# Mixture-of-experts stage: token rows turned through a DRAM scratch and a VectorE transpose instead of by TensorE

**Profiler page.** How to read it: one execution, slowest core, us unless ns; L and a number is a source line. 1 busy time by engine, 2 the same in 40 slices (tenths; PEclk the granted TensorE clock), 3 DMA queues, 4 the chain that set the end, 5 groups by cost and what they waited for, 6 DMA issues and landing times.

```text
span 5446.3 us, 145597 instructions
## 1 busy us (share of the span) xinstructions
PE 5252.5 (96%) x39044; PEld 4768.5 (88%) x39045; DVE 2214.4 (41%) x5351; ACT 1915.2 (35%) x3902; POOL 3204.7 (59%) x2320
## 2 busy tenths in 40 slices
PE   7999999999779999999999999999999999999998
PEld 6888888888569999999999999999999999999997
DVE  6888888888722222222222222222222222222222
ACT  3333333333123333333333333333333333333332
POOL 4787878787645555555555555555555555555554
PEclk9999999999889999999999999999999999999999
DMA  2111111111045555555555555555555555555555
GB/s 85 37 37 37 37 37 39 43 41 33 25 121 108 111 111 107 122 112 106 121 110 110 107 123 110 111 108 119 112 111 108 124 110 109 109 121 110 109 109 106
DMA packets 258357, 504.73 MB, mean 93 GB/s; under 512 B 118402, under 2 KB 118659, under 8 KB 249412
## 3 DMA queue, kind: packets, MB, share of 16 engines
q0 software_dynamic: 138640, 287.15, 29.4%
q1 hardware_dynamic: 119476, 214.36, 12.0%
HBM read 319.88 MB, written 181.48 MB: 92 GB/s over the span
## 4 chain that ended last, share of the span: by engine, by line
PE 54%; DMA 12%; issue 2%; POOL 2%; POOLq 1%; SPq 0%; ACTq 0%; ACT 0%; DVE 0%
PE bank L1613 16%; PE bank L1615 16%; PE bank L1614 16%; DMA out<-y,slot_b 8%; PE bank L1607 3%; DMA slot_b<-slots 3%; PE bank L1634 2%; POOL wlo L1411 1%; DMA xg<-h_rows,slot_b 1%; POOLq L1511 1%; POOL out L1504 1%; POOL xg L1497 0%; DMA raw<-in_w_experts 0%; POOLq L1513 0%; SPq L1458 0%
## 5 line engine op out<-in xcount | busy, mean ns | idle before, releaser
L1613 PE MATMUL bank<-whi,xhi 128*128 x4352 | 1513.9, 348 | 8.1 <-issue 4.4
L1614 PE MATMUL bank<-wlo,xhi 128*128 x4352 | 1467.5, 337 | 0.0
L1615 PE MATMUL bank<-whi,xlo 128*128 x4352 | 1467.3, 337 | 0.0
L1504 POOL DMA_INDIRECT out<-y,slot_b x544 | 860.2, 1581 | 923.8 <-DMA out<-y,slot_b 710.0
L1497 POOL DMA_INDIRECT xg<-h_rows,slot_b x549 | 545.9, 994 | 882.7 <-DMA slot_b<-slots 367.4
L1426 DVE TENSOR_TENSOR hm<-sg,bank 128x384 f32<-128x384 f32 x544 | 301.4, 554 | 1619.1 <-ACT sg L1565 1619.1
L1613 PEld LDWEIGHTS bank<-whi,xhi 128*128 128x128 f32 x4352 | 817.7, 188 | 22.9 <-issue 17.8
L1431 DVE TENSOR_TENSOR hlo<-bank,hhi 128x384 fp32r<-128x384 f32 x544 | 303.4, 558 | 1294.7 <-ACT hhi L1570 1294.7
L1614 PEld LDWEIGHTS bank<-wlo,xhi 128*128 128x128 f32 x4352 | 818.5, 188 | 0.0
L1615 PEld LDWEIGHTS bank<-whi,xlo 128*128 128x128 f32 x4352 | 816.7, 188 | 0.0
L1576 ACT ACTIVATE y<-bank,slot_b 128x512 f32<-128x512 f32 x544 | 374.9, 689 | 1097.7 <-PE bank L1615 1039.6
(11 more groups left out here) (214 smaller groups left out, 7381.1 us busy)
## 6 DMA issues: line engine op xcount, KB each, us to landing
raw<-in_w_experts SPq DMA_DIRECT2D x66, 2304.0 KB, 10.1
x<-in_x SPq DMA_DIRECT2D x64, 256.0 KB
out<-x SPq DMA_DIRECT2D x64, 256.0 KB
h_rows<-h SPq DMA_DIRECT2D x64, 256.0 KB, 3.1
slot_b<-slots SPq DMA_DIRECT2D x549, 1.0 KB, 1.7
xg<-h_rows,slot_b POOLq DMA_INDIRECT x549
out<-y,slot_b POOLq DMA_INDIRECT x544, 4.8
slots<-pay,posi POOLq DMA_INDIRECT x512, 2.1
```

The source lines that it names most:

```text
L1504: pool.indirect_dma_start(out_d, bass.IndirectOffsetOnAxis(ap=slot_b[:, j, 0:1], axis=0), y[:, j % 4, :], None, compute_op=ALU.add).then_i ...
L1613: nc.tensor.matmul(out, hi, w_hi[:, bass.ds(at, width)], start=start, stop=False)
L1614: nc.tensor.matmul(out, hi, w_lo[:, bass.ds(at, width)], start=False, stop=False)
L1615: return nc.tensor.matmul(out, lo, w_hi[:, bass.ds(at, width)], start=False, stop=stop)
```

**Old kernel.**

| | us |
|---|---|
| time, median of 3 | 5434.01 (5432.14 to 5437.6) |
| the profiled execution's own time | 5448.07 |
| its span | 5446.3 |
| PE busy in the span | 5252.5 (96%) |
| POOL (GpSimd) busy | 3204.7 (59%) |
| DVE (VectorE) busy | 2214.4 (41%) |
| ACT (ScalarE) busy | 1915.2 (35%) |

**Task.**

```python
x = hidden_states.reshape(-1, D)                    # 8192 x 512, layer-normed
scores = jax.nn.softmax(x @ gate_w.T, axis=-1)      # 64 experts
topk_w, topk_ids = jax.lax.top_k(scores, 8)
topk_w = topk_w / (topk_w.sum(axis=-1, keepdims=True) + 1e-20)
sort_idx = jnp.argsort(topk_ids.reshape(-1))
sorted_tokens = x[sort_idx // 8]                    # rows grouped by expert
g = ragged_dot(sorted_tokens, w_gate^T, group_sizes)    # 512 -> 384
u = ragged_dot(sorted_tokens, w_up^T, group_sizes)      # 512 -> 384
h = jax.nn.silu(g) * u
out = ragged_dot(h, w_down^T, group_sizes)              # 384 -> 512
y = (unsorted(out) * topk_w[..., None]).sum(axis=1)     # back to the tokens
x = x + y
```

**Modification.** TensorE no longer turns the token rows. After the gather, SyncE stores the tile as it is to a DRAM scratch (`keep`, one DMA of 256 KB) and loads it back with four DMAs (`move`), which put 32x128 pieces of a row at the partitions where a VectorE transpose, which turns each 32x32 block in its place, completes the job (`turn_x`). The turned rows then stand in SBUF, with the tokens of the four quads in an order that the two splits undo with strided access; the rows of the gate and up weights are permuted on the host to match. The gathers run nine tiles ahead instead of five, on slot loads of their own (`from_b`); the adds keep their slot loads (`slot_b`). On VectorE the split of the next tile comes before the product of this one, on ScalarE before its silu.

```diff
--- before.py
+++ after.py
@@ -1329,9 +1329,10 @@
     MIN_GROUPS, GROUPS = TOKENS * TOP // P // GROUP, NT // GROUP
     assert NT % GROUP == 0 and MAP_COLS * P >= NT + GROUP
     GU_COLS = DC * F
-    AHEAD = 5
+    AHEAD = GROUP + 1
     LATER = 7
-    assert AHEAD + 1 < LATER < GROUP
+    QUADS = P // 32
+    assert MAP_COLS * P >= NT + AHEAD + 1
     with ctx:
         def sb(name, shape, dt=F32):
             return ctx.enter_context(nc.sbuf_tensor(name, shape, dt))
@@ -1346,7 +1347,11 @@
         whi = sb("whi", [P, 2 * WCOLS], F32R)
         wlo = sb("wlo", [P, 2 * WCOLS], F32R)
         slot_b = sb("slot_b", [P, GROUP, 2], I32)
+        from_b = sb("from_b", [P, GROUP, 2], I32)
         xg = sb("xg", [P, GROUP, D])
+        xq = sb("xq", [P, GROUP, D])
+        xT = sb("xT", [P, 2, D])
+        rows_d = nc.dram_tensor("rows_by_quad", (GROUP, P, D), F32, kind="Internal").ap()
         xhi = sb("xhi", [P, 2, D], F32R)
         xlo = sb("xlo", [P, 2, D], F32R)
         sg = sb("sg", [P, 2, F])
@@ -1355,7 +1360,7 @@
         hlo = sb("hlo", [P, 2, F], F32R)
         y = sb("y", [P, 4, D])
         gate_b, up_b = psum[0:4:2], psum[1:4:2]
-        xT_b, hT_b = psum[4], psum[5]
+        hT_b = psum[5]
         down_b = psum[6:8]
 
         map_buffers, map_semaphores = tile_map
@@ -1364,8 +1369,11 @@
         slot_loaded = sems("slot_loaded", GROUP)
         gathered = sems("gathered", GROUP)
         added = sems("added", GROUP)
-        (XT_p, xhi_d, xlo_d, GU_p, silu_d, hm_d, HT_p, hhi_d, hlo_d, D_p, y_d) = (
-            sem("moe_" + m) for m in "XT_p xhi_d xlo_d GU_p silu_d hm_d HT_p hhi_d hlo_d D_p y_d".split())
+        from_loaded = sems("from_loaded", GROUP)
+        kept = sems("kept", GROUP)
+        moved = sems("moved", GROUP)
+        (xT_d, xhi_d, xlo_d, GU_p, silu_d, hm_d, HT_p, hhi_d, hlo_d, D_p, y_d) = (
+            sem("moe_" + m) for m in "xT_d xhi_d xlo_d GU_p silu_d hm_d HT_p hhi_d hlo_d D_p y_d".split())
 
         def field(t, f):
 
@@ -1405,6 +1413,18 @@
                 return 16 * (t // per + 1) if t >= 0 else 0
             return (16 // per) * t + (16 - (16 // per) * j)
 
+        def moves(t, j):
+
+            if isinstance(t, int):
+                return 64 * (t // GROUP + 1) if t >= 0 else 0
+            return (64 // GROUP) * t + (64 - (64 // GROUP) * j)
+
+        def by_chunk(ap):
+            return ap.rearrange("p (k c j) -> p c k j", k=DC, c=QUADS)
+
+        def by_token(ap):
+            return ap.rearrange("p (c k j) -> p c k j", c=QUADS, k=DC)
+
         def low_weights(engine, ordinal, columns, high_done, done):
 
             engine.wait_ge(high_done, ordinal + 1)
@@ -1415,10 +1435,16 @@
 
         @block.vector
         def _(dve):
+            def turn_x(t, j):
+                j = j % GROUP
+                dve.wait_ge(moved[j], moves(t, j))
+                dve.transpose(xT[:, j % 2, :], xq[:, j, :]).then_inc(xT_d, 1)
+
             def low_x(t, j):
                 dve.wait_ge(xhi_d, t + 1)
                 need(dve, GU_p, t - 1)
-                dve.tensor_tensor(xlo[:, j % 2, :], xT_b[:, :], xhi[:, j % 2, :].bitcast(F32), ALU.subtract).then_inc(xlo_d, 1)
+                dve.tensor_tensor(by_chunk(xlo[:, j % 2, :]), by_token(xT[:, j % 2, :]), by_chunk(xhi[:, j % 2, :]).bitcast(F32),
+                                  ALU.subtract).then_inc(xlo_d, 1)
 
             def hidden(t, j):
                 dve.wait_ge(silu_d, t + 1)
@@ -1433,12 +1459,14 @@
             dve.wait_ge(map_there, 32)
             last = last_group(dve)
             low_weights(dve, 0, GU, gu_hi, gu_split)
+            turn_x(0, 0)
             low_x(0, 0)
             low_weights(dve, 0, DOWN, down_hi, down_split)
 
             def step(t, j):
+                turn_x(t + 1, j + 1)
+                low_x(t + 1, j + 1)
                 hidden(t, j)
-                low_x(t + 1, j + 1)
                 low_h(t, j)
 
             run(dve, step, last)
@@ -1458,6 +1486,24 @@
                 first = sp.value_load(field(t, 0), min_val=0, max_val=TABLE_ROWS - P)
                 hold(sp, (map_there, 32), (added[j], turns(t - GROUP, j, GROUP)))
                 sp.dma_start(slot_b[:, j, :], slots_d[bass.ds(first, P), :]).then_inc(slot_loaded[j], 16)
+
+            def from_slots(t, j):
+                j = j % GROUP
+                first = sp.value_load(field(t, 0), min_val=0, max_val=TABLE_ROWS - P)
+                hold(sp, (map_there, 32), (gathered[j], turns(t - GROUP, j, GROUP)))
+                sp.dma_start(from_b[:, j, :], slots_d[bass.ds(first, P), :]).then_inc(from_loaded[j], 16)
+
+            def keep(t, j):
+                j = j % GROUP
+                hold(sp, (map_there, 32), (gathered[j], turns(t, j, GROUP)), (moved[j], moves(t - GROUP, j)))
+                sp.dma_start(rows_d[j, :, :], xg[:, j, :]).then_inc(kept[j], 16)
+
+            def move(t, j):
+                j = j % GROUP
+                hold(sp, (map_there, 32), (kept[j], turns(t, j, GROUP)), (xT_d, t - GROUP + 1))
+                for q in range(QUADS):
+                    sp.dma_start(xq[32 * q:32 * q + 32, j, :].rearrange("p (c n) -> p c n", c=QUADS),
+                                 rows_d[j, :, q * P:(q + 1) * P].rearrange("(c p) n -> p c n", c=QUADS)).then_inc(moved[j], 16)
 
             def after_split(t):
 
@@ -1471,18 +1517,26 @@
 
             def step(t, j):
                 slots(t, j)
+                from_slots(t + 4, j + 4)
+                keep(t + 1, j + 1)
+                move(t, j)
                 after_split(t - LATER)
 
+            for t in range(4):
+                from_slots(t, t)
             load(0)
+            keep(0, 0)
             run(sp, step, last)
             end = last_tile(sp, last)
-            for j in range(AHEAD):
-                slots(end + (1 + j), j)
+            move(end + 1, 0)
+            for j in range(4, AHEAD):
+                from_slots(end + (1 + j), j)
             for j in range(LATER):
                 after_split(end + (1 + j - LATER))
             ordinal = sp.value_load(field(end, 1), min_val=0, max_val=E - 1)
 
-            hold(sp, (map_there, 32), (raw_loaded, 16 * (ordinal + 3)), *((slot_loaded[j], 16 * last + 32) for j in range(AHEAD)),
+            hold(sp, (map_there, 32), (raw_loaded, 16 * (ordinal + 3)), *((slot_loaded[j], 16 * last + 16) for j in range(GROUP)),
+                 *((from_loaded[j], 16 * last + (48 if j == 0 else 32)) for j in range(GROUP)), (moved[0], 64 * last + 128),
                  *((added[j], 16 * last + 16) for j in range(GROUP)))
 
         @block.gpsimd
@@ -1493,8 +1547,8 @@
             def gather(t, j):
                 j = j % GROUP
 
-                hold(pool, (map_there, 32), (slot_loaded[j], turns(t, j, GROUP)), (XT_p, t - GROUP + 1))
-                pool.indirect_dma_start(xg[:, j, :], None, h2_d, bass.IndirectOffsetOnAxis(ap=slot_b[:, j, 0:1], axis=0)).then_inc(
+                hold(pool, (map_there, 32), (from_loaded[j], turns(t, j, GROUP)), (kept[j], turns(t - GROUP, j, GROUP)))
+                pool.indirect_dma_start(xg[:, j, :], None, h2_d, bass.IndirectOffsetOnAxis(ap=from_b[:, j, 0:1], axis=0)).then_inc(
                     gathered[j], 16)
 
             def add(t, j):
@@ -1527,7 +1581,7 @@
             add(end, GROUP - 1)
             low_next(end, DOWN, down_hi, down_split)
 
-            hold(pool, (map_there, 32), *((gathered[j], 16 * last + 32) for j in range(AHEAD)))
+            hold(pool, (map_there, 32), *((gathered[j], 16 * last + (48 if j == 0 else 32)) for j in range(GROUP)))
 
         @block.scalar
         def _(act):
@@ -1555,9 +1609,9 @@
                     high_weights(ordinal, *columns, done)
 
             def high_x(t, j):
-                act.wait_ge(XT_p, t + 1)
+                act.wait_ge(xT_d, t + 1)
                 need(act, GU_p, t - 1)
-                act.activation(xhi[:, j % 2, :], xT_b[:, :], ACT.Copy).then_inc(xhi_d, 1)
+                act.activation(by_chunk(xhi[:, j % 2, :]), by_token(xT[:, j % 2, :]), ACT.Copy).then_inc(xhi_d, 1)
 
             def silu(t, j):
                 act.wait_ge(GU_p, t + 1)
@@ -1572,6 +1626,7 @@
             def weigh(t, j):
                 j = j % GROUP
                 act.wait_ge(D_p, t + 1)
+                act.wait_ge(slot_loaded[j], turns(t, j, GROUP))
                 need(act, added[(j - 4) % GROUP], turns(t - 4, (j - 4) % GROUP, GROUP))
                 act.activation(y[:, j % 4, :], down_b[j % 2][:, :], ACT.Copy, scale=slot_b[:, j, 1:2].bitcast(F32)).then_inc(y_d, 1)
 
@@ -1580,8 +1635,8 @@
             high_weights(0, *DOWN, down_hi)
 
             def step(t, j):
+                high_x(t + 1, j + 1)
                 silu(t, j)
-                high_x(t + 1, j + 1)
                 before, now = beginning(t - 1), beginning(t)
                 if not is_first(t):
                     weigh(t - 1, j - 1)
@@ -1598,14 +1653,6 @@
         def _(pe):
             pe.wait_ge(map_there, 32)
             last = last_group(pe)
-
```

(20 more changed lines are left out.)

**Predicted.** TensorE bounds the expert stage before, GpSimd's chain after. GpSimd's 6.9 us a tile plus 0.42 for later adds and slot loads gives 7.32, 0.18 above today's: 98 us more, 5530 us, range 5230 to 5850.

**Effect.** New time over old: 1.091, so slower.

| | before | after |
|---|---|---|
| time, median | 5435.73 us (5432.14 to 5437.6) | 5927.89 us (5926.67 to 5935.89) |
| ratio after / before | | 1.091, 95% interval 1.0897 to 1.0923 |
| profiled span | 5446.3 us | 5925.1 us |

The account below looks back on a forecast made before the run.

Parts of the forecast that it names:

- Adds landing later: GpSimd's chain in the expert stage: adds land 0.7 us later on about half the tiles, costing 0.35 us a tile.
- VectorE's work: VectorE in the expert stage: it has room for the added transpose; no time was charged for it.
- late slot loads: Shared DMA queue: longer weight loads, and slot loads behind the scratch traffic, cost 0.05 to 0.1 us a tile.
- TensorE saves 0.44 us a tile, 240 us: Expert stage: removing four row transposes saves this over 544 tiles; by TensorE alone the kernel would end at 5194 us.
- GpSimd, with 6.9 us a tile, is the next limit, and 5305 us the best: Expert stage: without its waits for ScalarE's products, GpSimd's chain is 0.24 us a tile under today's pace, 130 us in all.
- The load itself: Hardware DMA queue: 37.90 MB took 11.8%; another 71.7 MB would take at least 22%, more in 512-byte pieces.
- Gathers nine tiles ahead may take away the slot waits: GpSimd's gathers: if the waits for slots (94.9 us) also go, the time could be 5200 us.

**Why the prediction was wrong.**

Forecast was 5530 us, 5230 to 5850; measured 5927.89. Slower was right, but by 98 us in place of 492, and the reason given for it was not the one that held. Adds landing later, the term that carried the loss, didn't happen; VectorE's work was put at nothing, since it had time left; and late slot loads were put at 0.1 us a tile at most.

**The main cause** is two limits of nearly the same size, either of which holds the expert stage at about 8.0 us a tile (7.14 before).

1. VectorE stands still behind GpSimd. The turned rows came to SBUF, so that VectorE's subtraction reads two operands from SBUF, and while GpSimd subtracts the weights of the next expert it took up to 7 us instead of 0.69. TensorE then waits for the product `hm`, and goes on at a lower granted clock (0.59 over 8 us behind one such wait).
2. Slot loads come late. SyncE issues seven transfers a tile instead of one, and waited for adds only 55 us in 1000 instead of 514. The slot load of a gather is issued in a step that begins with waiting for an add, and with so little slack the delay is passed on: gathers waited for slots 70 times in 1000 us, 244.6 us in all (10 times, 94.9 us, before, each behind a load of weights). Adds stand behind gathers in GpSimd's order and so come late, and ScalarE and TensorE in the end wait for them.

With the turned rows in PSUM alone the kernel took 5926 us, with the slot loads three steps earlier alone 5934 us, and with both 5512 us. That the pair gives back 416 of the 492 us shows that it is these two; that neither gives back anything clear of noise alone is why a single repair would have acquitted both. A kernel with the rows in PSUM, the slot loads left late and fewer transfers wasn't tried, so whether fewer transfers alone would also lift the second limit stays open.

Now the steps of the forecast.

- *TensorE saves 0.44 us a tile, 240 us.* The transposes are gone, but not their whole price. With both repairs and without any round trip the stage ran at 7.00 us a tile (5145 / 36 tiles in 1000 us), 0.14 less than before, and the kernel took 5374 us, not 5194. Idle time ahead of the first weight loads of the products rose from 4.6 to 46.7 us in 1000; with the 6.3 us that stood ahead of the removed row transposes, this is 10.9 / 140 = 0.08 before and 46.7 / 143 = 0.33 us a tile after, so 0.25 us of the 0.44 came back as a gap of issue, some 135 us over 544 tiles; another 0.05 us a tile isn't accounted for. That the four transposes had covered this gap is inferred; it wasn't tried by itself.
- *GpSimd, with 6.9 us a tile, is the next limit, and 5305 us the best.* This step missed. GpSimd needed less once its slots came early: without a round trip it waited 52.5 us for results in 1000 and could do a tile in (1000 - 52.5) / 143 = 6.6 us, under TensorE's 7.00.
- *Adds land 0.7 us later on half the tiles, 0.35 us a tile.* This step carried the forecast of a loss, and it is false. The 4.9 us it started from were the median of all adds, with the DMA engines 0.53 busy already, and the median from issue to landing stayed at 4.9 us at 0.68, and was 5.0 with both repairs at 0.75. The right direction was luck: it came from a wrong reason. A store and one reload a tile, with both repairs made, cost 5437 - 5374 = 63 us in all. The load itself was forecast well: the hardware queue's share rose from 11.8% to 33.5% (the added bytes for 140 tiles are 73.4 MB, not 71.7, which changes nothing).
- *Slot loads behind the scratch traffic, 0.05 to 0.1 us a tile.* This failed too: the right place, sized far too small. The median landing of a gather's slot load did rise only from 1.7 to 2.5 us. What counted was when SyncE came to issue it, and gathers waited 244.6 us in 125 tiles, about 2 us a tile. Repaired last, with the rows already in PSUM, this was worth 414 us, 0.76 us a tile. The issues of three more reloads cost 5512 - 5437 = 76 us even after the two repairs.
- *VectorE has room for its transpose.* Its busy share did have room (0.25 before in the stage), and the transpose took its 0.70 us. This is the step that failed worst, a term put at nothing: it asked only for time, and not from where the operands of the instruction behind it now come. That subtraction rose from 691 to 1579 ns on average; taken away with the slot loads already early, it gave back 422 us, 0.78 us a tile.
- *Gathers nine tiles ahead may take away the slot waits.* They couldn't: the slot load for tile t+9 still stood behind the wait for the add of tile t-3, as the one for t+5 had before. Moved three steps earlier, the waits vanished.

The account from before to after, by kernels that differ step by step: transposes off TensorE, gathers nine tiles ahead, both limits away and no scratch, -62 us; a store and one reload a tile, +63; four reloads, +76; either of the two main limits, +414 to +422, and the other on top, nothing.

What stays open: why the two limits lie so near each other (5926 and 5934 us), which looks like a coincidence of this kernel; and how the gap ahead of the first products splits between TensorE's sequencer and the new order on ScalarE and VectorE. The first limit doesn't need the scratch: without any round trip but with both operands in SBUF the kernel took 5781 us, 407 more than with one of them in PSUM and the slot loads early (5374), and with the round trip the first limit cost 422 (5934 against 5512).

**What to carry to other kernels.**

When a buffer moves from PSUM to SBUF, look at every VectorE instruction that reads it: if its other operand is in SBUF as well and GpSimd computes from SBUF, VectorE's instruction can stand still until GpSimd's has ended. Count the queue that issues transfers as an engine: its wait time in the profile before (514 us in 1000) is its slack, and seven issues a tile left 55 us of it. And when one repair shows no gain although the trace says that its target is gone, look for a second limit and try both together before dropping either.

**What the runs showed of the hardware that was not expected.**

- VectorE's subtraction with both operands in SBUF took 6.96 us, started 0.29 us after a 6.70 us subtraction of GpSimd; with one operand in PSUM the same 128x512 subtraction took 690 to 694 ns in all 125 cases. The section "🔬 SBUF: two separate sides" of the page "SBUF — State Buffer" of the Trainium skill describes the shared port pair as an exclusive lock, and the trace agrees.
- VectorE's transpose of 128x512 took 0.70 us to SBUF and 0.72 us to PSUM, and ran at that speed beside GpSimd.
- An add (256 KB, indirect) kept its median of 4.9 to 5.0 us from issue to landing while the busy share of the DMA engines went from 0.53 before to 0.75 with both repairs; single ones took 11 to 12 us, and the one of 12.4 that was looked at was issued beside a load of weights.
- Four reloads of 64 KB took SyncE 1.8 to 2.4 us to issue, and the shortest steps with seven transfers, register work included, 6.1 to 6.2 us.
